# A ViT block on one core: image chunks of 6, 9, 9 and 8, and four pieces of work moved in their engines' orders

## The edit

The chunks become 6, 9, 9 and 8 images (2, 3, 3 tiles and the rest), so a chunk's patches are 216, 324, 324 and 288 columns, and each later chunk has an input array and a buffer of its own. The weights of values and paths are issued ahead of the second chunk's last channel. In the tensor engine's order the second half of the output product of block 2 comes ahead of turning block 4, and turning phi of tile 10 ahead of turning block 5; the scalar engine's copies follow the second. On the vector engine the mask of tile 3 moves from behind the mask of tile 2 to behind the products of tile 6. No arithmetic changes.

```diff
-    CI = B // CHUNKS
+    CHUNK_ENDS = (6, 15, 24, 32)
...
-        first = sb("first", [128, C, KC, D + CP])
-        xT = sb("xT", [128, LATER, C, KC, CP])
+        first = sb("first", [128, C, KC, D + chunk_patches(0)])
+        xT = [sb(f"xT{c}", [128, C, KC, chunk_patches(c)]) for c in range(1, CHUNKS)]
...
         def chunk_of(t):
-            return (min(B, (t + 1) * IT) - 1) // CI
+            return next(c for c in range(CHUNKS) if min(B, (t + 1) * IT) <= CHUNK_ENDS[c])
...
-            for c in range(C):
-                patch_block(1, c)
+            patch_block(1, 0)
+            patch_block(1, 1)
             sp.dma_start(wvp[:], wvp_in_rows).then_inc(wvp_in, 16)
+            patch_block(1, 2)
...
             score(8)
             score(9)
             weigh(3)
+            feed_forward_out(2, 1)
             turn_normed(4)
-            feed_forward_out(2, 1)
             attention_out(5)
             feed_forward_out(3, 0)
             feed_forward_out(3, 1)
+            turn_phi(10)
             turn_normed(5)
-            turn_phi(10)
             attention_out(6)
             hidden_layer(2)
...
             normed_columns(4)
+            phi_columns(5)
             normed_columns(5)
-            phi_columns(5)
             activated(2)
...
             keep_allowed(2)
-            keep_allowed(3)
             normalise(0)
             normalise_ctx(1)
             normed(0)
             products(6)
+            keep_allowed(3)
             normalise(1)
             normed(1)
             tokens(3, 1)
```

More of the change, by code:

```diff
@@ L13, with vit_block @@
 ZERO_POINT = 128.0
-def vit_block(nc, first_in, patches_in, columns_in, wvp_in_rows, bp, wo_in_rows, fc1_q, fc1_scales, fc2_q, fc2_scales,
+def vit_block(nc, first_in, patches1_in, patches2_in, patches3_in, columns_in, wvp_in_rows, bp, wo_in_rows, fc1_q, fc1_scales, fc2_q, fc2_scales,
               fc2_bias, out):
@@ L20, in vit_block @@
     NP = T - 1
-    LATER, C, _, KC, CP = patches_in.shape
-    CHUNKS = LATER + 1
+    later_in = (patches1_in, patches2_in, patches3_in)
+    CHUNKS = 1 + len(later_in)
+    C, _, KC, _ = patches1_in.shape
     KT = C * KC
@@ L53, in vit_block, with chunk_images, chunk_patches @@
     FIRST_SIGN = 2
+    def chunk_images(c):
+        return CHUNK_ENDS[c] - (CHUNK_ENDS[c - 1] if c else 0)
+    def chunk_patches(c):
+        return chunk_images(c) * NP
     def images(t):
@@ L220, in patches_of @@
         def patches_of(chunk, c, ih):
-            return xT[:, chunk - 1, c, ih] if chunk else first[:, c, ih, D:]
+            return xT[chunk - 1][:, c, ih] if chunk else first[:, c, ih, D:]
         def hidden_block(p, j):
@@ L233, in patch_block @@
             def patch_block(chunk, c):
-                sp.dma_start(xT[:, chunk - 1, c], patches_in[chunk - 1, c]).then_inc(x_in[chunk - 1][c], 16)
+                sp.dma_start(xT[chunk - 1][:, c], later_in[chunk - 1][c]).then_inc(x_in[chunk - 1][c], 16)
             for ih in range(KC):
@@ L420, in first_products @@
                     for e in range(E2):
-                        mm(token_bank(0, e)[:, 0:CP], weights_of(0, ih, e), patches_of(0, 0, ih), start=(ih == 0), stop=False)
+                        mm(token_bank(0, e)[:, 0:chunk_patches(0)], weights_of(0, ih, e), patches_of(0, 0, ih), start=(ih == 0), stop=False)
             def more_products(c):
@@ L426, in more_products @@
                     for ih in range(KC):
-                        last = mm(token_bank(0, e)[:, 0:CP], weights_of(c, ih, e), patches_of(0, c, ih), start=False,
+                        last = mm(token_bank(0, e)[:, 0:chunk_patches(0)], weights_of(c, ih, e), patches_of(0, c, ih), start=False,
                                   stop=(c == C - 1 and ih == KC - 1))
@@ L436, in project @@
                         pe.wait_ge(x_in[chunk - 1][c], 16)
-                    last = mm(token_bank(chunk, e)[:, 0:CP], weights_of(c, ih, e), patches_of(chunk, c, ih), start=(k == 0),
+                    last = mm(token_bank(chunk, e)[:, 0:chunk_patches(chunk)], weights_of(c, ih, e), patches_of(chunk, c, ih), start=(k == 0),
                               stop=(k == KT - 1))
@@ L862, in tokens @@
                 dve.wait_ge(tok_psum, E2 * c + e + 1)
-                of_chunk = image_rows(hT[:, e, c * CI * T:(c + 1) * CI * T], T)[:, :, 1:T]
-                found = token_bank(c, e)[:, 0:CP].rearrange("p (b n) -> p b n", b=CI)
+                n = chunk_images(c)
+                start = CHUNK_ENDS[c] - n
+                of_chunk = image_rows(hT[:, e, start * T:(start + n) * T], T)[:, :, 1:T]
+                found = token_bank(c, e)[:, 0:chunk_patches(c)].rearrange("p (b n) -> p b n", b=n)
                 where = posb[:, e, 1:T].rearrange("p (o n) -> p o n", o=1)
-                tt(of_chunk, found, where.broadcast_to([128, CI, NP]), ALU.add).then_inc(hT_ready, 1)
+                tt(of_chunk, found, where.broadcast_to([128, n, NP]), ALU.add).then_inc(hT_ready, 1)
             def products(t):
@@ L1063, in laid_out @@
     B, C, IMG, _ = x.shape
-    PATCH, CI = 16, 8
+    PATCH, CHUNK_ENDS = 16, (0, 6, 15, 24, 32)
     GRID = IMG // PATCH
-    pixels = x.reshape(B // CI, CI, C, GRID, 2, PATCH // 2, GRID, PATCH)
-    patches = pixels.transpose(0, 2, 5, 7, 4, 1, 3, 6).reshape(B // CI, C, 128, 2, CI * GRID * GRID)
+    pixels = x.reshape(B, C, GRID, 2, PATCH // 2, GRID, PATCH).transpose(1, 4, 6, 3, 0, 2, 5)
+    pixels = pixels.reshape(C, 128, 2, B, GRID * GRID)
+    patches = [pixels[:, :, :, a:b].reshape(C, 128, 2, -1) for a, b in zip(CHUNK_ENDS, CHUNK_ENDS[1:])]
     tokens = tok_W.T.reshape(C, 2, 128, tok_W.shape[0]).transpose(0, 2, 1, 3)
@@ L1074, in laid_out @@
         "first": first,
-        "patches": patches[1:],
+        "patches1": patches[1],
+        "patches2": patches[2],
+        "patches3": patches[3],
         "columns": np.concatenate(columns, axis=1),
```

## What the kernel has to compute

```python
tokens = einsum('bnd,ed->bne', patchify(x, 16), W) + b              # 32 x 36 x 256
h = concat([cls_token, tokens], axis=1) + pos_embedding             # 32 x 37 x 256
paths = sigmoid(h @ Wp + bp)                                        # 8 heads, depth 5
agree = pq * pk + (1 - pq) * (1 - pk)                               # each query, each key
sim = cumprod(agree, -1).sum(-1) / 5                                # then the causal mask
ctx = softmax(sim) @ (h @ Wv)
h = layernorm(h + ctx @ Wo)
y = silu((norm_rows(h) * gamma + beta) @ dequant(fc1) + fc1_bias)   # 1024 hidden columns
h = layernorm(h + h + 0.5 * (y @ dequant(fc2) + fc2_bias))
```

## Baseline

| | |
|---|---|
| time, median of 3 runs | 144.91 us (144.4 to 145.32) |
| the profiled execution: its own time | 144.98 us |
| the profiled execution: its span | 143.3 us |
| TensorE matmul busy | 136.4 us (95%) |
| VectorE busy | 72.8 us (51%) |
| ScalarE busy | 55.9 us (39%) |
| GpSimd busy | 45.3 us (32%) |
| mean granted TensorE clock | 0.998 |

### One profiled run, no edit

The page is one execution under the profiler, slowest core; times in us unless marked ns, Lnnn a source line. Parts: engine busy times, 40 slices in busy tenths (PEclk is TensorE's granted clock), DMA queues, the critical chain, the costliest instruction groups (busy, mean ns, idle before and its releaser), DMA issues.

```text
span 143.3 us, 2707 instructions
## 1 busy us (share of the span) xinstructions
PE 136.4 (95%) x1026; PEld 109.4 (76%) x1026; DVE 72.8 (51%) x147; ACT 55.9 (39%) x115; POOL 45.3 (32%) x126
## 2 busy tenths in 40 slices
PE   6999999999999999999999999999999999999960
PEld 6677777877657796678887787887888888888850
DVE  4201312582994997759850578630999103520241
ACT  3000221634343759704549602747205442545000
POOL 6210301123046502662480135660055502520022
PEclk9999999999999999999999999999999999999999
DMA  4999999200000000000010001100001100020011
GB/s 136 362 387 409 323 432 425 117 0 0 5 0 2 5 2 2 0 14 0 0 41 0 0 0 41 37 0 0 0 5 37 37 0 5 2 74 0 0 37 37
DMA packets 4387, 10.64 MB, mean 74 GB/s; under 512 B 631, under 2 KB 1943, under 8 KB 3863
## 3 DMA queue, kind: packets, MB, share of 16 engines
q1 hardware_dynamic: 4224, 10.43, 19.4%
q10 hardware_dynamic: 150, 0.05, 0.2%
HBM read 9.26 MB, written 1.21 MB: 73 GB/s over the span
## 4 chain that ended last, share of the span: by engine, by line
PE 82%; DVE 9%; DMA 4%; issue 2%; ACT 1%; SPq 1%; POOLq 0%; POOL 0%; DVEq 0%; ACTq 0%
PE bank_s L559 23%; PE bank_z L589 15%; PE bank_z L437 5%; PE bank_w L589 5%; DMA first<-in_first 4%; PE bank_p L454 4%; PE bank_o L437 4%; PE bank_p L455 3%; DVE recip L892 3%; PE bank_s L484 3%; PE bank_o L532 2%; PE bank_o L533 2%; PE bank_s L543 2%; PE bank_w L437 2%; PE bank_p L501 2%
## 5 line engine op out<-in xcount | busy, mean ns | idle before, releaser
L559 PE MATMUL bank_s<-hnT,w 128*128 128x256 f32 (+1 forms) x160 | 33.1, 365 | 0.0
L559 PEld LDWEIGHTS bank_s<-hnT,w 128*128 128x128 f32 x160 | 28.5, 190 | 3.8 <-ACT hnT L771 0.4
L589 PE MATMUL bank_z<-w,act 128*128 128x256 f32 x112 | 26.3, 380 | 0.0
L589 PEld LDWEIGHTS bank_z<-w,act 128*128 128x128 f32 x112 | 20.9, 190 | 2.7
L761 ACT ACTIVATE act<-bank_s,columns_sb 128x256 f32<-128x256 f32 (+1 forms) x40 | 16.2, 455 | 15.8 <-PE bank_s L559 15.8
L771 ACT ACTIVATE hnT<-bank_s,columns_sb 128x128 f32<-128x128 f32 (+1 forms) x20 | 7.8, 446 | 26.4 <-PE bank_s L543 26.4
L333 POOL TENSOR_TENSOR rstd<-var,exponents 128x3 f32<-128x3 f32 (+1 forms) x10 | 8.8, 883 | 22.9 <-DVE var L905 22.8
L892 DVE RECIPROCAL recip<-bank_p 128x222 f32<-128x222 f32 (+1 forms) x6 | 8.8, 1466 | 7.7 <-PE bank_p L509 7.7
L353 POOL TENSOR_TENSOR fvar<-fmv,quarter_eps 128x1 f32<-128x1 f32 (+1 forms) x10 | 1.9, 191 | 33.1 <-DVE fmv L934 33.1
L885 DVE TENSOR_TENSOR probs<-probs,allowed 111x888 f32<-111x888 f32 (+1 forms) x11 | 11.6, 1096 | 0.6 <-ACT probs L752 0.6
L320 POOL TENSOR_TENSOR signs<-signs 111x8 f32<-111x8 f32 (+1 forms) x11 | 3.0, 273 | 26.9 <-ACT signs L723 26.9
(11 more groups left out here) (114 smaller groups left out, 213.5 us busy)
## 6 DMA issues: line engine op xcount, KB each, us to landing
xT<-in_patches SPq DMA_DIRECT2D x9, 288.0 KB, 7.2
q<-in_fc_q SPq DMA_DIRECT2D x2, 1024.0 KB, 12.6
s<-in_fc_scales SPq DMA_DIRECT2D x2, 1024.0 KB, 14.6
out<-fin SPq DMA_DIRECT2D x9, 128.0 KB, 1.7
first<-in_first SPq DMA_DIRECT2D x2, 544.0 KB, 6.0
first<-in_first SPq DMA_DIRECT2D x2, 272.0 KB, 3.0
wvp<-in_wvp SPq DMA_DIRECT2D x1, 296.0 KB, 7.4
wo<-in_wo SPq DMA_DIRECT2D x1, 256.0 KB, 7.9
```

The source lines that it names most:

```text
L559: last = mm(block[:, i], w1[:, e, f * 128:(f + 1) * 128], hnT[p % 2][:, e, 0:n], start=(e == 0), stop=(e == E2 - 1))
L589: last = mm(z_bank(b)[0:w, 0:D], act2[:, f, in_pair(b)], w2[:, f, :], start=(f == 0), stop=(f == FB - 1))
```

## Timing with the edit

New time over old: 0.997, so close to no change.

| | before | after |
|---|---|---|
| median of 20 runs each | 145.25 us (144.4 to 145.63) | 144.78 us (143.94 to 145.13) |
| ratio | | 0.997 (95%: 0.9955 to 0.9984) |
| the profiled execution: time, span | 144.98, 143.3 us | 145.09, 143.3 us |
| mean granted TensorE clock | 0.998 | 0.991 |

The change makes the kernel 0.3% faster: 0.003 x 145.25 is 0.44 us, with 0.23 to 0.65 us by the interval. What they show is where the time moved.

The account below looks back on a forecast made before the run. The prediction took the tensor engine, busy for 95% of the span, as the bound. A net 0.2 us from the start and 0.6 from the moves sum to 0.8, taken as 0.7: 144.2 us, range 143.1 to 145.3.

Parts of the forecast that it names:

- the start gains 0.7 and gives back 0.5: First image chunks: smaller first transfers start the tensor engine 0.7 us earlier, changed product widths return 0.5; net 0.2 us gained.
- The price of the wider products: Later chunks of nine images: 48 products at 281 ns each instead of 250.
- The engine's start on the second channel: First chunk's transfers: 472 columns instead of 544, 13% fewer, letting the tensor engine go on up to 0.73 us earlier.
- The products behind it: First chunk's products left after the landing: 16 of 216 columns at 190 ns each instead of 250.
- the moves: Later mask, earlier output product and turned phi: 0.6 us counted of 1.0 us of tensor engine waits.
- the 0.5 us ahead of the second attention output: Tensor engine's wait at L527: the later mask brings the first normalised block earlier and takes off most of 0.5 us.
- the other two waits: Tensor engine: the earlier feed-forward product covers the 0.3 us wait for the exponentials, turned phi part of another 0.2 us.
- The feared stall: Second chunk's larger third channel, queued behind the values' weights, stalls the tensor engine: 146.5 us; slower by over 1% got 0.09.

## Looking back

### Why the prediction was right in direction and too large in size

The change makes the first image chunk smaller (6 images instead of 8) and two later ones larger (9), issues the weights of values and paths earlier, and moves four pieces of work in their engines' orders (a mask, two pieces on the tensor engine, and the scalar engine's copies for one of these). The forecast was 144.2 us, 0.7 us or 0.5% faster than the 144.91 us then known. Measured was a ratio of 0.997, 0.44 us. The measured time of 144.78 us lies inside its range of 143.1 to 145.3, but the kernel before measured 145.25 us over 20 runs, and against that the forecast stood 1.05 us below, over twice what came. So 0.34 us of the distance lies in the first three runs of the kernel before, which were faster than the later ones.

**The main cause of the outcome is the moved work, not the chunks.** With the mask and the two swaps alone and four chunks of 8 images, the kernel took 144.56 us against 145.16, ratio 0.996, and the stretch from the second chunk's first product to the last product shrank from 127.29 to 126.83 us, 0.46 us of waits of the tensor engine removed. With the chunks of 6, 9, 9 and 8 alone it took 145.38 against 145.16 us, ratio 1.0027: the chunks (with the earlier issue of the weights) took part of that gain back. The two ratios multiply to 0.9987, a little above the interval of the whole change (0.9955 to 0.9984); their own intervals leave room for that.

**The step that failed: "the start gains 0.7 and gives back 0.5", a net gain of 0.2 us.** The prediction let the engine go on 0.73 us earlier behind the first transfers, made the first chunk's 16 products behind that point 16 x (0.250 - 0.190) = 0.96 us shorter, and charged 48 x 0.031 = 1.49 us for the wider products of the later chunks; the last two make the 0.5 given back. The traces have 0.49, 0.79 and 1.44 us. So the start gained 1.28 us and cost 1.44: 0.16 us lost where 0.2 us gained was said. With the chunks alone the ratio says 0.39 us lost (0.06 to 0.73); that they lose is shown by it, while the parts rest on seven traces, one of each kernel, and are estimates.

- The price of the wider products was right. In the trace of the chunks alone the stretch behind the second chunk's first product is 1.44 us longer: twelve products take 3.36 us instead of 3.00, four times over.
- The engine's start on the second channel was mis-sized. The prediction took the landing of this channel for the moment at which the engine goes on. In the four traces with a first chunk of 8 images that moment is 7.30, 7.51, 7.51 and 7.85 us, in the three with a first chunk of 6 it is 6.93, 7.11 and 7.11: means of 7.54 and 7.05, 0.49 us. The transfer itself took 5.6, 5.8, 5.5 and 6.1 us from issue to landing against 5.2, 5.4 and 4.7, on average 0.65 us less. That is near the 0.73 us scaled from its bytes, though single executions differ by 0.6 us with the same bytes; why they do was not tried. The rest went where the transfer had landed before the engine was done with the first channel: with a first chunk of 6 and the values' weights put back it landed at 6.4 us, but the engine was busy with that, at half its rate, until 7.11.
- The products behind it were mis-sized too, since full rate and no further wait were taken for granted. Up to the second chunk they took 3.99, 3.99, 3.99 and 3.88 us with 288 columns and 3.30, 3.26 and 2.97 with 216, on average 0.79 us less. The shortest, 2.97 us, is about what 16 x 0.18 promises; the other two lost 0.3 us each. In the changed kernel's own trace the first four products took 1.11 us instead of 0.73; the engine was still at half its rate for the first 0.6 us of them. With the chunks alone the engine stood still again for the third channel's transfer: the weight load there has 0.30 us of idle time, ended by this transfer.

Between the 0.2 us gained that was said and the 0.16 lost in the traces lie 0.36 us, most of what is missing from the forecast; the moves fell 0.14 us short. That the direction came out is owed to the moves alone: the start was counted as a gain and was a loss.

**The moves were nearly right, for reasons only half right.** Of 1.0 us of waits, 0.6 was counted; the traces show 0.46, the ratio 0.58. The forecast expected most of the 0.5 us ahead of the second attention output from the mask. With the mask alone moved, the wait went from 0.49 to 0.34 us, and the kernel took 144.89 us against 145.12 (ratio 0.9983, interval 0.996 to 1.0006): with the mask out of the way, the statistics behind it wait 0.75 us for the tensor engine's own first attention output. Before the change they had run at 40.03 us, 0.2 us behind the end of that output (39.82), which could be read in the vector engine's timeline ahead of time. The two swaps (an output product ahead of one turned block, turned phi ahead of another) took away the other two waits, 0.47 us together, and kept 0.30 by the trace: 0.40 us at the place, less 0.1 that the hidden layer now spends waiting for the scalar engine's copies. With the swaps alone the kernel took 145.02 us against 145.16, which does not stand clear of the noise.

**The feared stall did not come.** As the strongest case against itself the prediction named 146.5 us, by a stall at the second chunk's third channel, now larger and queued behind the values' weights; it gave no terms for that time. No wait for the second chunk or the values' weights appears after the change, and with these weights put back behind the second chunk's third channel the stretch behind the start is the same 128.27 us.

### What to carry to other kernels

A smaller first piece pays only as far as the engine can use the earlier landing: here 0.65 us of landing became 0.49 us of earlier work. What it leaves out returns at full price behind the landing if the engine is saturated there, 1.44 us here, so price both sides before resizing. Before counting a wait as won, look at what the waiting engine's supplier would itself wait for once the obstacle is gone: here a mask of 1.07 us taken off the path freed 0.15 us. When executions begin up to half a microsecond apart, compare the stretch behind the scattered start; there the parts added up to 0.01 us.

### What was not expected of the hardware

The tensor engine's first products run at half the rate, and the moment at which that ends moves from run to run. After the change, products of 216 columns follow each other every 0.36 us from 4.61 us on and every 0.18 us from 8.22 us on; with the values' weights late, the same products already come every 0.19 us from 7.11 us on. That is a factor of two, as between the clock's two levels, 1.2 and 2.4 GHz, with the engine working since 1.1 us in both. The profile's rows tell the granted clock as 1.00 in all of these stretches, but the trace's record of the clock begins, at full speed, only at 7.72 us in the first of these traces and at 7.21 us in the second, where the spacing halves; over all seven traces it begins between 5.48 and 7.72 us. So a granted clock of 1.00 near the start of a trace can mean that there is no record, and the spacing of the products is what to read. The Trainium skill ("TensorE: Matmul & The Clock Gate", What you observe) says that the spacing of back-to-back matmuls nearly halves once the engine has been kept busy, and that the moment varies between runs; these traces agree, with 0.36 and 0.18 us.

The start is a lottery of half a microsecond: with the same first chunk of 8 images, the engine went on with the second channel at anything from 7.30 to 7.85 us. That is more than the whole effect of this change, and part of why the two traced executions had one span: the changed kernel's second chunk began 0.88 us earlier in them, where the means of the traces are 1.28 us apart.
